# Weight preparation moved in among the groups' work, with loads on two queues

**Profile.** One profiled execution on the slowest core, in us unless ns is written; L12 is line 12 of the kernel. 1 busy time (PEld: TensorE's weight loads), 2 busy tenths in 40 slices (PEclk: granted clock), 3 DMA queues, 4 the chain that ended last, 5 costly groups with the idle time before them and its releaser, 6 DMA issues.

```text
span 1437.5 us, 35296 instructions
## 1 busy us (share of the span) xinstructions
PE 1339.2 (93%) x13985; PEld 1126.8 (78%) x13985; DVE 1102.2 (77%) x2603; ACT 1092.5 (76%) x2613; POOL 716.6 (50%) x1074
## 2 busy tenths in 40 slices
PE   2889999999999999999999999999999999999985
PEld 1678877778878888878888788877887788787863
DVE  4467788787887868887887878878788777888774
ACT  3667778778778787886797777978878868878763
POOL 1454445554555545564465445555554654555422
PEclk8989999999999999999999999999999999999996
DMA  5441022321233121230223202322202302023000
GB/s 174 72 77 13 5 60 45 64 42 32 40 45 68 27 48 29 64 71 16 46 38 72 49 16 38 67 46 46 47 22 56 68 19 53 21 51 57 1 1 30
DMA packets 196981, 65.94 MB, mean 46 GB/s; under 512 B 176976, under 2 KB 195664, under 8 KB 196816
## 3 DMA queue, kind: packets, MB, share of 16 engines
q1 hardware_dynamic: 196816, 63.69, 21.8%
HBM read 13.31 MB, written 8.39 MB: 15 GB/s over the span
## 4 chain that ended last, share of the span: by engine, by line
PE 66%; ACT 14%; DVE 8%; SPq 4%; DMA 4%; issue 2%; POOL 2%; ACTq 0%; DVEq 0%; POOLq 0%
PE ps L673 26%; PE ps L681 13%; PE ps L647 5%; ACT gates L1051 3%; PE ps L739 3%; PE ps L664 3%; PE ps L823 3%; PE ps L859 2%; DMA xT_lo<-p_more 2%; PE ps L755 2%; SPq L505 2%; PE ps L776 2%; ACT state L1094 1%; PE ps L906 1%; PE ps L727 1%
## 5 line engine op out<-in xcount | busy, mean ns | idle before, releaser
L673 PE MATMUL ps<-aT_hi,wt_hi 128*128 128x256 f16 x1152 | 267.0, 273 | 0.8 <-ACT aT_hi L1070 0.5
L673 PE MATMUL ps<-aT_hi,wt_lo 128*128 128x256 f16 x1152 | 266.9, 273 | 0.0
L681 PE MATMUL ps<-aT_lo,wt_hi 128*128 128x256 f16 x1152 | 171.6, 273 | 0.4 <-DVE aT_lo L1334 0.4
L607 POOL TENSOR_TENSOR rh_lo<-state,rh_hi 128x512 f16<-128x512 f32 x96 | 111.3, 1162 | 113.6 <-ACT rh_hi L1082 113.2
L1051 ACT ACTIVATE gates<-ps,neg_max 128x128 f32<-128x128 f32 x512 | 146.5, 382 | 7.8 <-DVE neg_max L1293 7.7
L602 POOL TENSOR_TENSOR fT_lo<-state,fT_hi 128x512 f16<-128x512 f32 x64 | 74.5, 1165 | 124.4 <-ACT fT_hi L1101 124.3
L579 POOL TENSOR_TENSOR state<-gates,state 128x512 f16<-128x512 f32 x64 | 75.3, 1178 | 115.2 <-ACT state L1056 115.2
L1012 ACT ACTIVATE feat<-resid,neg_mr,rstd 128x256 f32<-128x256 f32 x192 | 105.0, 598 | 33.3 <-POOL neg_mr L622 32.9
L673 PEld LDWEIGHTS ps<-aT_hi,wt_hi 128*128 128x128 f16 x1152 | 113.2, 98 | 15.8 <-ACT aT_hi L1070 1.6
L1262 DVE BATCH_NORM_STATS2 stats<-resid 128x6 f32<-128x256 f32 x320 | 120.5, 419 | 5.5
L673 PE MATMUL ps<-fT_hi,wt_hi 128*128 128x256 f16 x512 | 121.3, 277 | 2.3 <-ACT fT_hi L1004 1.4
(11 more groups left out here) (224 smaller groups left out, 4460.3 us busy)
## 6 DMA issues: line engine op xcount, KB each, us to landing
x_in<-in_x_dram SPq DMA_DIRECT2D x32, 256.0 KB, 3.2
out_dram<-gates SPq DMA_DIRECT2D x32, 256.0 KB, 2.3
gates<-in_L_gnn_w_w_dram SPq DMA_DIRECT2D x3, 512.0 KB, 4.5
state<-in_L_gnn_u_w_dram SPq DMA_DIRECT2D x2, 256.0 KB, 6.4
xT_hi<-x_hi SPq DMA_TRANSPOSE x32, 2.4
xT_lo<-x_lo SPq DMA_TRANSPOSE x32, 2.5
aT_hi<-state SPq DMA_TRANSPOSE x32, 2.4
aT_lo<-state SPq DMA_TRANSPOSE x32, 2.5
```

The source lines that it names most:

```text
L607: nc.gpsimd.tensor_tensor(rh_lo[g][:, :, :], rh[g], rh_hi[g][:, :, :], ALU.subtract) \
L673: nc.tensor.matmul(chunked(bank(g, b))[:, c, :], w(k, c), f_hi[:, k, :], start=start and c == 0 and k == 0 and n == 0, stop=False, skip_gr ...
L681: last = nc.tensor.matmul(chunked(bank(g, b))[:, c, :], w_hi(k, c), f_lo[:, k, :], start=False, stop=stop and k == KC - 1, skip_group_chec ...
```

**Old kernel.**

| | before |
|---|---|
| time, median of 3 runs | 1437.99 us (1437.58 to 1438.61) |
| the profiled execution, its time / its span | 1439.49 us / 1437.5 us |
| TensorE busy (PE) | 1339.2 us, 93% |
| VectorE / ScalarE / GpSimd busy | 1102.2 / 1092.5 / 716.6 us |
| mean granted TensorE clock | 0.98 |
| ScalarE's table load at the start ends at | 2.0 us |
| TensorE busy from 1380 us to the end | 36.00 of 57.50 us |

**Reference program.**

```python
def _L0(x, w_qkv, w_proj, b_proj, ln_gamma, ln_beta, mask):      # attention, 8 heads of 32
    q, k, v = split_heads(x @ w_qkv)
    attn = softmax(where(mask == 0, -inf, q @ k.T * scale))
    o = (attn @ v) @ w_proj + b_proj
    return o + layernorm(o) * ln_gamma + ln_beta
def _L1(x, adj, ...):                                              # three gated steps
    h = x
    for _ in range(3):
        av = concatenate([adj @ h, adj @ h], axis=-1)
        z = sigmoid(lin(av, w3_w, w3_b) + lin(h, u3_w, u3_b))
        r = sigmoid(lin(av, w4_w, w4_b) + lin(h, u3_w, u3_b))
        hv = tanh(lin(av, w5_w, w5_b) + lin(r * h, u5_w, u5_b))
        h = (1 - z) * h + z * hv
    return h
def _L2(x, W, a, beta, mask):                                      # graph attention
    h = x @ W
    e = leaky_relu(h @ a1 + (h @ a2).T, 0.2) * mask
    return elu(softmax(e) @ h + beta * h)
def _L3(x, adj, Wq, Wk, Wv):                                       # relations, scaled row by row
    rel = adj.T * ((x @ Wq.T) @ (x @ Wk.T).T)
    return (rel / norm(rel, axis=2)) @ (x @ Wv.T)
for layer in (_L0, _L1, _L2, _L3):
    x = layernorm(x + layer(x))
```

**Patch.** The preparation becomes a fifth sequence of pieces, digit 4 of TURNS, with semaphores of its own for each part. SyncE issues the loads of `w_qkv`, x of group 0, `adj`, x of group 1, the three pairs of weights, x of groups 2 and 3, and the GAT weights; ScalarE issues the 20 others itself. `w_qkv` gets a buffer of its own, and the raw weights lie in buffers of groups 2 and 3. The maps are made in the banks of groups 2 and 3 (4 to 7). Groups 0 and 1 begin with their queries once `qkv_made` and `far_made` are reached; groups 2 and 3 wait ahead of their queries, and groups 0 and 1 ahead of their projection, for all of the preparation (`after_prep`). GpSimd makes the eight copies of Wv's parts, which ScalarE and VectorE made before in sixteen. The orders of all five engines are new over the whole run.

In the diff a line of "..." stands for lines left out (of removed lines for most of the old preparation).

```diff
--- before.py
+++ after.py
 TURNS = {
     "PE":
-        "00101100213120023112020331312000200011133111202000200002022313100131210010302013030010012330212102002002"
...
+        "00144404444001114100221312332230130100200200113131120103200200000220230113223310101111001001310021012011"
...
     "DVE":
-        "01001100112030223120132313020201013310120203010230202103013010232011001031103210201302300230132003110102"
...
+        "44444444044444444001400111410201312233223010320203130110102203202130102101101031010103013021021021201201"
...
     "ACT":
-        "12030100110000231121120300101322211230333222210303003300101102100000103102120201021201203130000131130100"
...
+        "40421440044434044441011000111210003212103311222323033222233313000000012011010110101201321001210101010101"
...
     "POOL":
-        "10133220001010122133002210033101102021203213032310032130001203011021031020210232201013010320103122131023"
...
+        "01123024444440440101013212332023030011011201201210203103302310012112023310010230310102102231031101003220"
...
     "SP":
-        "10013322000011100100111123223222322303333010101020000000311121121111223302222222303033313333000030100001"
...
+        "40101322300010110010011211232322323232303301100230010000010112111111222223220122233330333333000130201000"
...
 }
@@ -226,6 +227,7 @@
         far16 = sb("far16", [P, 4, N], F16)
         qkv_hi = sb("qkv_hi", [P, KC, 3 * D], F16)
         qkv_lo = sb("qkv_lo", [P, KC, 3 * D], F16)
+        qkv_raw = sb("qkv_raw", [P, KC, 3 * D], F32)
         proj_hi = sb("proj_hi", [P, KC, D], F16)
         proj_lo = sb("proj_lo", [P, KC, D], F16)
         wt_hi = sb("wt_hi", [P, 6, KC, D], F16)
@@ -335,25 +337,36 @@
         eT_hi = [t[:, 0, :].rearrange("p (i n) -> p i n", n=N) for t in rh_hi]
         eT_lo = [t[:, 0, :].rearrange("p (i n) -> p i n", n=N) for t in rh_lo]
+        spare = [t[:, :, :, :].rearrange("p a s n -> p (a s n)").bitcast(F32) for t in p16_more]
         pair_raw = [t[:, :, :, :].rearrange("p a b c -> p (a b c)").rearrange("p (c d) -> p c d", c=KC)
-                    for t in gates[0:3]]
-        square_raw = [m for t in state[1:4] for m in squares_of(t)]
-        proj_raw = square_raw[5]
-        summed = [feat[n][:, :, :] for n in range(4)]
-        qkv_raw = [t[:, :, :, :].rearrange("p a b c -> p (a b c)")[:, 0:3 * D] for t in (gates[3], state[0])]
...
+                    for t in gates[2:4]] + [spare[2].rearrange("p (c d) -> p c d", c=KC)]
+        summed = [t[:, :, 0:D] for t in pair_raw]
+        u3_raw, u5_raw = squares_of(state[2])
+        wq_raw, wk_raw = squares_of(state[3])
+        wv_raw, proj_raw = feat[2][:, :, :], feat[3][:, :, :]
         gat_raw = [t[:, :, :].rearrange("p a b -> p (a b)")[:, 0:D + 2] for t in resid[2:4]]
+        a_row, a_junk = spare[3][:, 0:2 * D], spare[3][:, 2 * D:3 * D]
+        wv_hi, wv_lo = aT_hi[3], aT_lo[3]
+        ld_qkv = sem("ld_qkv")
+        ld_adj = sem("ld_adj")
+        ld_pairs = sem("ld_pairs")
         ld_squares = sem("ld_squares")
         ld_rows = sem("ld_rows")
         ident_made = sem("ident_made")
-        prep_v = sem("prep_v")
...
+        qkv_made = sem("qkv_made")
...
+        qkv_split = sem("qkv_split")
+        far_made = sem("far_made")
+        sums_made = sem("sums_made")
+        dots_made = sem("dots_made")
+        rows_made = sem("rows_made")
+        bias_made = sem("bias_made")
+        rest_split = sem("rest_split")
+        rest_made = sem("rest_made")
+        map_ps = sem("map_ps")
+        map_hid = sem("map_hid")
+        map_lod = sem("map_lod")
+        mov_made = sem("mov_made")
         in_bank = Rises(ctx, nc, "in_bank", IN_BANK)
@@ -446,9 +459,9 @@
                             yield from pieces
                         yield
-        def program(turns, steps):
-            walkers = [walk(steps, g) for g in GROUPS]
+        def program(turns, steps, prep):
+            walkers = [walk(steps, g) for g in GROUPS] + [prep()]
             for g in turns:
                 next(walkers[int(g)])
@@ -457,28 +470,26 @@
         WEIGHTS = (W34, W4, W5, U3, U5, WV, WM)
+        MAP_BANKS = (4, 5, 6, 7, 4, 5, 6)
+        ADJ_BANK = 7
+        MAPS = len(WEIGHTS) + 1
         def parts_of(n):
             return (wv_hi[:, :, :], wv_lo[:, :, :]) if n == WV else (wt_hi[:, n], wt_lo[:, n])
-        square_loads = [
...
+        def map_bank(place):
+            return ps[:, MAP_BANKS[place], :]
+        def square(w):
+            return w.rearrange("(c p) i -> p c i", p=P)
+        square_loads = [(u3_raw, square(u3_w)), (u5_raw, square(u5_w)), (wv_raw, square(wv)), (wq_raw, square(wq)),
+                        (wk_raw, square(wk))]
+        pair_loads = [(raw, square(w)) for raw, w in zip(pair_raw, (w3_w, w4_w, w5_w))]
+        gat_loads = [(gat_raw[0][:, 0:D], gat_w[0:P, :]), (gat_raw[1][:, 0:D], gat_w[P:2 * P, :]),
+                     (a_row, gat_a.rearrange("k a -> a k").to_broadcast([P, 2 * D]))]
         row_loads = [
-            (gat_raw[0][:, 0:D], gat_w[0:P, :]),
...
+            (proj_raw, square(w_proj)),
             (beta_col[:, :], row_of(gat_beta).to_broadcast([P, 1])),
             (bproj_row[:, :], row_of(b_proj).to_broadcast([P, D])),
             (gamma_row[:, :], row_of(ln_gamma).to_broadcast([P, D])),
@@ -487,6 +498,7 @@
             (bias_raw[:, n, c:c + 1], v[c * P:(c + 1) * P].rearrange("(p a) -> p a", a=1))
             for n, v in enumerate((w3_b, w4_b, w5_b, u3_b, u5_b)) for c in range(KC)
         ]
+        ROWS = 16 * (len(gat_loads) + len(row_loads))
         block = ctx.enter_context(nc.Block())
@@ -534,13 +546,21 @@
                 sp.dma_start(out_rows[:, bass.ds(trip * (len(GROUPS) * GR) + g * GR, GR), :], out_sb[g]) \
                     .then_inc(out_stored[g], 16)
-            for dst, src in square_loads:
-                sp.dma_start(dst, src).then_inc(ld_squares, 16)
-            for dst, src in row_loads:
-                sp.dma_start(dst, src).then_inc(ld_rows, 16)
-            for g in GROUPS:
-                load(g, 0)
-            program(TURNS["SP"], {"x_split": x_split, "scores": scores, "load_next": load_next, "norm3": norm3})
+            def prep():
+                for c in range(KC):
+                    sp.dma_start(qkv_raw[:, c, :], w_qkv[c * P:(c + 1) * P, :]).then_inc(ld_qkv, 16)
+                load(0, 0)
+                sp.dma_start(adj_sb[:, :], adj).then_inc(ld_adj, 16)
+                load(1, 0)
+                for dst, src in pair_loads:
+                    sp.dma_start(dst, src).then_inc(ld_pairs, 16)
+                load(2, 0)
+                load(3, 0)
+                for dst, src in gat_loads:
+                    sp.dma_start(dst, src).then_inc(ld_rows, 16)
+                yield
+            program(TURNS["SP"], {"x_split": x_split, "scores": scores, "load_next": load_next, "norm3": norm3}, prep)
             for g in GROUPS:
                 sp.wait_ge(out_stored[g], out_stored.at(g, TRIPS, 0))
@@ -567,6 +587,8 @@
                                         ALU.subtract).then_inc(x16_lod[g], 1)
                 yield
                 pool.wait_ge(x16_lod[g], x16_lod.at(g, trip, 1))
+                if trip == 0:
+                    pool.wait_ge(rows_made, 1)
                 nc.gpsimd.tensor_tensor(x_in[g][:, :, :], x_in[g][:, :, :],
                                         shift_row[:, :].unsqueeze(1).to_broadcast([P, GR, D]), ALU.add) \
                     .then_inc(xb_done[g], 1)
@@ -632,10 +654,18 @@
                 nc.gpsimd.tensor_tensor(rel_norm[g][:, :], sq_sum[g][:, :], neg_half[:, :], ALU.pow) \
                     .then_inc(rn_done[g], 1)
+            def prep():
+                pool.wait_ge(map_lod, 6)
+                for part, whole in ((mov_hi, wv_hi), (mov_lo, wv_lo)):
+                    for g in GROUPS:
+                        nc.gpsimd.tensor_copy(part[g][:, :, 1:3, :].rearrange("p c q n -> p c (q n)"), whole[:, :, :]) \
+                            .then_inc(mov_made, 1)
+                        yield
             program(TURNS["POOL"], {"x_split": x_split, "scores": scores, "inner_norm": inner_norm,
...
-                           "norm3": rsqrt_of(AFTER3)})
+                           "norm3": rsqrt_of(AFTER3)}, prep)
         @block.tensor
         def _(pe):
@@ -695,6 +725,11 @@
             def queries(g, trip, _n):
+                if trip == 0:
+                    pe.wait_ge(qkv_made, KC)
+                    pe.wait_ge(far_made, 2)
+                    if g >= 2:
+                        after_prep(g)
                 pe.wait_ge(x_turned[g], x_turned.at(g, trip, 32))
                 if trip > 0:
                     pe.wait_ge(ss_done[g], ss_done.at(g, trip - 1, 1))
@@ -970,19 +1007,36 @@
             pe.wait_ge(ident_made, 6 + 2 * len(GROUPS))
-            pe.wait_ge(prep_v, 5)
-            srcs = [summed[0], summed[1], summed[2], square_raw[0], summed[3], square_raw[2]]
...
-            pe.wait_ge(prep_done, 1)
+            def prep():
```

(193 more changed lines are left out.)

133 lines of the change are left out of this document (36 added, 97 removed).

**Effect.** The kernel now needs 0.72% less time.

| | before | after |
|---|---|---|
| median | 1438.15 us (1437.58 to 1438.61) | 1428.86 us (1427.22 to 1431.51) |
| ratio, 95% interval | | 0.9928 [0.991, 0.9946] |
| span of the profiled execution | 1437.5 us | 1425.4 us |
| TensorE busy | 1339.2 us | 1335.9 us |

A forecast was written before the change was run, and what follows sets the result against it. TensorE was taken as busy for 1241.73 of 1280 us from 100 to 1380 us, leaving the idle start to win. 1438 us less 15 for earlier starts plus 2 for losses gave 1425, taken as 1424 us, range 1413 to 1434 us.

The forecast's parts named there:

- The first queries: At the start, groups 0 and 1: first queries near 17.5 us, some 20 us earlier, behind ScalarE's issue of 20 loads.
- the sum: Whole run: 1438 us, less 15 us for earlier starts, plus 2 us for losses, giving 1425 us, taken as 1424 us.
- The queries of groups 2 and 3: At the start, behind all maps and eight GpSimd copies: near 33 us against about 42 us, 9 us earlier.
- step from starts to time: Whole run: the mean lead of both pairs of groups, 15 us, was taken off the kernel's time.
- Half of the work of ScalarE from 50 to 100 us: ScalarE, busy 40.05 us in that stage: two groups' exponentials, half its work there, move forward with their queries.
- the preparation's matmuls and the clock: TensorE: 7.59 us of preparation matmuls between the groups' matmuls, and a possibly lower granted clock, cost 2 us together.
- The middle and the end: After the start: the sum has no term for the middle, and the unfilled end stays as it is.
- The strongest way to the other side: Middle 1280 us: new fixed orders lose more than the start wins, 1.5% or 19 us, about 1443 us; chance of slower 0.08.

**Why the prediction was right, and where its steps missed.**

**The direction and the place were right.** The prediction said that groups 0 and 1, started before the weights are ready, move work of TensorE forward into its idle time at the start. The kernel took 1428.86 us against 1438.15 us, ratio 0.9928 [0.991, 0.9946]; predicted were 1424 us and a range of 1413 to 1434 us. The main cause is that early start, put to use by orders made for it. With the early start taken out and the new orders kept, the kernel took 1439.0 us, ratio 0.9992 [0.9976, 1.0007]: nothing of the gain was left. With the early start and the orders of before it took 1434.66 us, 0.9965 [0.9945, 0.9984]; with neither, 1438.18 us, 0.9991 [0.9978, 1.0004]. So the new orders are worth nothing that can be measured without the early start, and with it about 0.004, 6 us of 1439 (0.9928 against 0.9965, on two chips; a variant of the changed kernel on the same chip as the 0.9965, with 15 loads issued by GpSimd, had 0.9938, and that interval and the other's overlap).

**The first queries came 5.5 us later than the sum had them.** The prediction put them at 17.5 us: 20 loads issued by ScalarE at 0.47 us each from 2 us on, and 6 us from conversion to matmul. They came at 22.97 us. The 20 issues took 14.6 us (0.73 to 15.35 us), 0.73 us each, and the table load came behind them, 15.38 to 16.66 us. The 0.47 us was one issue of the kernel before, whose 29 took 0.54 us each on average. This alone accounts for the lateness in the profiled execution, but a second limit stood at the same place. Without the ten bias loads ScalarE was through with its issues at 6.6 us and converted group 0 at 8.15 us, and the first matmul still came at 22.93 us, with no measurable change of the time (0.9933 against 0.9924). What held it there was the landing of group 2's input at 17.9 us, 12.5 us after its issue at 5.4 us, for which ScalarE waits in its fixed order ahead of group 1's input and of the second half of `w_qkv`; all of group 0's queries hang on these. In a second execution of the changed kernel that input landed at 18.05 us, and ScalarE waited for it for 0.44 us. So the two limits ended within half a microsecond of each other there, and taking away one of them could win nothing. The prediction had counted what the engines do and left out when the loads land. What fewer issues bring when ScalarE's order does not ask for group 2 so early was not tested.

**The queries of groups 2 and 3 were put too early on both sides.** The prediction had them at 33 us, against about 42 us before, 9 us earlier. The 42 us was a misreading: the matmuls at 42.61 us are group 1's queries. By the order of steps on TensorE (0 0 1 0 1 1 0 0 2 1 3 ...) the queries of groups 2 and 3 are those at 49.23 and 51.52 us in the timeline of before:

```profile
49.23 0.28 PE L673 MATMUL ps<-xT_hi,qkv_hi 128*128 128x256 f16 x1
...
51.52 0.28 PE L673 MATMUL ps<-xT_hi,qkv_hi 128*128 128x256 f16 x1
```

After, they begin at 45.06 and 48.66 us. They may not start before GpSimd's last copies of Wv, which its order puts behind a step of group 0, and the transposed adjacency, which is the last piece of all. But by the timeline of after these were made at 43.90 and 44.51 us, and TensorE did not wait for them: from 41.83 us on it worked without a gap on steps of groups 0 and 1, which its new order puts ahead of group 2:

```profile
42.74 1.16 POOL L661 COPY mov_lo<-aT_lo 128x512 f16<-128x512 f16 x2
...
42.81 0.33 PE L1032 MATMUL ps<-ident,adj_sb 128*128 128x128 f32 x1
...
44.23 0.28 DVE L1310 CAST adjT<-ps 128x128 f16<-128x128 f32 x1
...
45.06 0.28 PE L703 MATMUL ps<-xT_hi,qkv_hi 128*128 128x256 f16 x1
```

With the orders of before, which ask for group 2 sooner, TensorE stood idle for 4.91 us for the copies and began group 2 at 45.42 us. So the preparation was ready about 11.5 us later than the 33 us of the prediction, and filling the wait for it with other groups' steps is one thing that the new orders do.

**That the sum came near the time is luck.** The four groups' first queries moved forward by 15.0, 14.8, 4.2 and 2.9 us. Their mean is 9.2 us where the prediction had 15, and the time fell by 9.3 us. But the mean is no price of a start. With the early start and the orders of before the four leads were 14.9, 14.3, 3.8 and 2.2 us, a mean of 8.8 us, and the time fell by 5.0 us. In the changed kernel with 15 of ScalarE's 20 loads issued by GpSimd instead they were 12.1, 11.7, -0.6 and -1.9 us, a mean of 5.3 us, and the time fell by 9.3 us. The prediction's step from starts to time thus failed, and its range held the time although both of its starts and their price were off. Two smaller terms did not show either. Half of the work of ScalarE from 50 to 100 us was to move forward, but ScalarE was still busy for 35.17 us of that stretch, against 40.05 us, and TensorE gained 1.9 us there. And 2 us were to be lost to the preparation's matmuls and the clock, but TensorE's busy time fell by 3.3 us, and the granted clock from 0 to 100 us was 0.93 against 0.88.

**The middle and the end, which the prediction left alone, both moved, and nearly cancelled.** TensorE's idle time from 100 to 1300 us fell from 35.4 to 27.1 us and that from 1300 us to the end rose from 24.4 to 30.4 us. Both shifts stayed when all groups waited for the preparation (27.8 and 31.0 us). With the orders of before the end was as before (24.3 us with the early start, 24.2 us without) and the middle nearly so (32.8 us in both), so the most of both shifts is the new orders'; what made the other 2.6 us of the middle is open. The strongest way to the other side, that the new orders lose in the middle, did not come about: they won there and lost the most of it again at the end. Why they lose there, and how far that trade is free, was not measured.

**The new way of preparing, with loads on two queues, brought nothing by itself.** With neither the early start nor the new orders, the kernel took 1438.18 us, 0.9991 [0.9978, 1.0004]; the second queue alone, without the other changes of the preparation, was not tested. Between 2 and 16 us the kernel before moved 338 GB/s with one queue and the changed one 354 GB/s with two, with the DMA engines' share at 1.00 and 1.04. The Trainium skill says in "DMA: Bandwidth & Descriptors", section "Issuing engines are not separate DMA queues", that transfers started by different engines run on the same 16 DMA engines and interleave, and that only the issuing time is saved. The two rates agree with it.

**What to carry to other kernels.**

Where a start is bound by loads, ask of each engine's fixed order which load its next step waits for, and when that load lands by the trace; an engine that is free early gains nothing if the next step in its order belongs to a later input. An early start of some groups needs orders made for it: with the orders of before it gained 5.0 us, with new ones 9.3 us. Neither the first groups' lead nor the mean over the groups gives the time: a mean lead of 8.8 us was worth 5.0 us, one of 5.3 us was worth 9.3 us. Idle time that new orders take out of the middle has to be looked for at the end before it is counted.

**What the runs showed of the hardware.**

With more engines issuing, single loads took longer to land. Loads of the square weight matrices (256 KB) took 6.4 to 7.0 us from issue to landing with all on one queue, and 5.4 to 9.2 us with two; with GpSimd as a third issuer the median of the four first inputs rose from 9.4 to 13.8 us. The total rate from 2 to 16 us was 338 GB/s with one queue and 354 GB/s with two, and 284 GB/s with the third. From one queue to two the order of the loads changed as well, so the number of queues is not shown to be the cause there.

With two queues an issue by ScalarE took 0.73 us on average, against 0.54 us by SyncE alone before (29 issues from 0.74 to 16.50 us). The longest were those of the ten bias loads of 0.5 KB (6.83 to 15.35 us, 0.85 us each), which SyncE alone had issued in 0.53 us each (11.17 to 16.50 us). With GpSimd issuing too, SyncE needed 6.29 us to issue the inputs of groups 2 and 3, against 1.27 us in the changed kernel. The cause of the longer issues was not tested.
